# Third batch's token tiles in other PSUM banks, and LoRA passes of 64 rows in different row groups

## The diff under test

Token tile 0 of batch 2's stage 3 goes into bank 2 rather than bank 4, and the held-back tile 3, which comes last, into bank 2 behind it; tiles 1 and 2 move by a bank. The fills of the three stages become 2, 2 and 4 slices instead of 2, 3 and 3. In the fills two slices are computed one after the other, and then their two adapter passes: one has its 64 rows of weights and data in rows 0 to 63 of the array, the other a second copy in rows 64 to 127. The adapter's stacks are therefore held twice on the partitions: the A stack has eight parts and is now split one batch at a time, its product has 128 output rows, and the stack of Bm is loaded twice. In batch 0 the second spread of a bias stands behind the pair of slices 2 and 3; before, it stood between slices 3 and 4. The copy of its row on ScalarE (`last_rows`) stays behind the gate of slice 2.

```diff
--- before.py
+++ after.py
@@ -88,7 +88,7 @@
         stage_l = sb("stage_l", [P, STAGES, KT, D], F32R)
         fold = sb("fold", [P, KT, 2 * D])
         bias = sb("bias", [P, STAGES, D])
-        a_stack = sb("a_stack", [P, B * KT, 4, RANK], F32R)
+        a_stack = sb("a_stack", [P, KT, 8, RANK], F32R)
         p_stack = sb("p_stack", [P, T], F32R)
         a_raw = sb("a_raw", [P, B, KT * RANK])
         q_stack = sb("q_stack", [P, 2 * D], F32R)
...
@@ -306,7 +307,8 @@
             return bank[ENT_BANK[st // 2] + k][:, :]
 
         Y_BANK, S_BANKS, NORM_BANK = KT, 3, 3
-        FILL = ((0, 1), (2, 3, 4), (5, 6, 7))
+        FILL = ((0, 1), (2, 3), (4, 5, 6, 7))
+        HALF = 4 * RANK
         SUMS = 3 + 4 + 4
 
         def spread_bank(n):
...
@@ -325,12 +327,12 @@
 
             return amp if bb < 2 else path_t
 
-        LATE_BANK = {1: 2, 2: 0, 3: 1}
-        LAST_SLICE = {1: 5, 2: 6, 3: 7}
+        LATE_BANK = {0: 2, 1: 0, 2: 1, 3: 2}
+        LAST_SLICE = {0: 5, 1: 6, 2: 7}
 
         def is_late(b, st, i):
 
-            return b == B - 2 and st == STAGES - 1 and i in LATE_BANK
+            return (b, st) == (B - 2, STAGES - 1) and i > 0
 
         def late_after(st):
 
...
@@ -347,7 +349,7 @@
 
         def y_bank(b, st, i):
 
-            return LATE_BANK[i] if is_late(b, st, i) else Y_BANK + i
+            return LATE_BANK[i] if (b, st) == (B - 2, STAGES - 1) else Y_BANK + i
 
         def used_before(b, st, i):
 
...
@@ -389,8 +391,9 @@
             def load_stack(bb):
 
                 rows = q_pool[bass.ds(adapter[bb], 1)].rearrange("o h r c -> (o h r) c")
-                sp.dma_start(q_stack[0:2 * RANK, :].bitcast(F32), rows).then_inc(stack_in, 16)
-                for j in (2, 3):
+                for half in (0, HALF):
+                    sp.dma_start(q_stack[half:half + 2 * RANK, :].bitcast(F32), rows).then_inc(stack_in, 16)
+                for j in (2, 3, 6, 7):
                     sp.dma_start(q_stack[j * RANK:(j + 1) * RANK, :].bitcast(F32), rows[0:RANK]).then_inc(stack_in, 16)
 
             for g, (kind, l, k) in enumerate(STEPS):
...
@@ -608,6 +611,15 @@
                 stage_sum(st, k)
                 stage_high(st, k)
 
+            def adapter_high(bb):
+
+                if bb:
+                    act.wait_ge(p_mm, bb)
+                adapter = a_raw[:, bb, :].rearrange("p (k r) -> p k r", r=RANK).unsqueeze(2).broadcast_to(
+                    [P, KT, 3, RANK])
+                for half in (0, 4):
+                    nc.scalar.activation(a_stack[:, :, half:half + 3, :], adapter, ACT.Copy).then_inc(a_hi, 1)
+
             def front_high(m):
 
                 act.wait_ge(q_mm, 2)
...
@@ -616,7 +628,7 @@
 
             def p_high(bb, source):
                 act.wait_ge(p_mm, bb + 1)
-                nc.scalar.activation(p_stack[0:4 * RANK, :], source[0:4 * RANK, :], ACT.Copy).then_inc(p_hi, 1)
+                nc.scalar.activation(p_stack[:, :], source[:, :], ACT.Copy).then_inc(p_hi, 1)
 
             def x_high(bb, k):
                 act.wait_ge(x_in, bb * 16 + 16)
...
@@ -810,6 +820,7 @@
                     act.wait_ge(llo, KT)
                     act.wait_ge(col_set, 1)
                 if with_next:
+                    adapter_high(b + 1)
                     for k in range(KT):
                         x_high(b + 1, k)
                 for m in range(KT):
...
@@ -976,9 +987,15 @@
                 nc.vector.scalar_tensor_tensor(q_l[:, h * D:(h + 1) * D], bank[h][:, :], col[:, SCALE:SCALE + 1],
                                                q_h[:, h * D:(h + 1) * D].bitcast(F32), ALU.mult,
                                                ALU.subtract).then_inc(q_lo, 1)
-            dve.wait_ge(a_split, 3)
-            nc.vector.tensor_tensor(a_stack[:, :, 3, :], a_raw[:, :, :].rearrange("p b (k r) -> p (b k) r", r=RANK),
-                                    a_stack[:, :, 2, :].bitcast(F32), ALU.subtract).then_inc(a_split, 1)
+            def adapter_low(bb):
+
+                for n in range(2):
+                    dve.wait_ge(a_hi, 2 * bb + n + 1)
+                    nc.vector.tensor_tensor(a_stack[:, :, 4 * n + 3, :],
+                                            a_raw[:, bb, :].rearrange("p (k r) -> p k r", r=RANK),
+                                            a_stack[:, :, 4 * n + 2, :].bitcast(F32), ALU.subtract).then_inc(a_lo, 1)
+
+            adapter_low(0)
             dve.wait_ge(m_act, KT)
             def h_product(bb, m, place, gate):
                 dve.wait_ge(sin_done, bb * KT + m + 1)
...
@@ -1357,10 +1375,14 @@
                 for k in range(KT):
                     for n, (a, v) in enumerate(((mb_h, x_h), (mb_l, x_h), (mb_h, x_l))):
                         nc.tensor.matmul(dst, a[:, k, c], v[:, k, :], start=k == 0 and n == 0, stop=False)
+
+            def slice_adapter(bb, s, dst, half):
+
                 if s == 0:
-                    pe.wait_ge(stack_in, 48 * (bb + 1))
-                    pe.wait_ge(p_lo, bb + 1)
-                nc.tensor.matmul(dst, q_stack[:, c], p_stack[:, :], start=False, stop=True).then_inc(s_mm, 1)
+                    pe.wait_ge(stack_in, 96 * (bb + 1))
+                    pe.wait_ge(p_lo, 2 * bb + 2)
+                nc.tensor.matmul(dst, q_stack[half:half + HALF, slice_columns(s)], p_stack[half:half + HALF, :],
+                                 start=False, stop=True, tile_position=(half, 0)).then_inc(s_mm, 1)
 
             def first_slice(s):
 
...
@@ -1390,7 +1413,7 @@
 
             for k in range(FT):
                 if k == 0:
-                    pe.wait_ge(p_lo, 1)
+                    pe.wait_ge(p_lo, 2)
                 ent_step(1, k)
                 if k in SLICE_STEP:
                     first_slice(SLICE_STEP[k])
...
@@ -1406,7 +1429,7 @@
                 s = slice(i * P, (i + 1) * P)
                 dst = bank[y_bank(b, st, i)][:, :]
                 before = used_before(b, st, i)
-                if is_late(b, st, i):
+                if (b, st) == (B - 2, STAGES - 1) and i in LAST_SLICE:
                     pe.wait_ge(s_act, (B - 1) * NSLICE + LAST_SLICE[i] + 1)
                 elif before is None:
                     if i >= 2:
...
@@ -1459,9 +1482,16 @@
                     pe.wait_ge(s_act, (b + 1) * NSLICE + s - 1)
                 if b == 0 and s < S_BANKS:
                     pe.wait_ge(stage_done, 3 * KT + 1 + s)
-                if s == 1:
-                    pe.wait_ge(p_lo, b + 2)
+                if b == 0 and s == 1:
+                    pe.wait_ge(p_lo, 2 * b + 4)
                 slice_product(b + 1, s, bank[s % S_BANKS][:, :])
+
+            def next_pair(b, s):
+
+                next_slice(b, s)
+                next_slice(b, s + 1)
+                for n in range(2):
+                    slice_adapter(b + 1, s + n, bank[(s + n) % S_BANKS][:, :], n * HALF)
 
             def batch(b, with_next):
                 for st in range(STAGES):
...
@@ -1476,11 +1506,13 @@
                         if st == 0:
                             if b == 0:
                                 pe.wait_ge(stage_done, 3 * KT + 2)
-                            p_product(b + 1, p_bank(b))
-                        for s in FILL[st]:
-                            if b == 0 and s in (2, 4):
-                                spread_bias(2 + s // 4)
-                            next_slice(b, s)
+                            p_product(b + 1, p_bank(b)[:, :])
+                        if b == 0 and st == 1:
+                            spread_bias(2)
+                        for s in FILL[st][::2]:
+                            next_pair(b, s)
+                        if b == 0 and st == 1:
+                            spread_bias(3)
                         norm_product(b, st)
 
             for b in range(B):
```

More of the change, by code:

```diff
@@ L228, in build @@
         zlo = sem("zlo")
-        a_split = sem("a_split")
+        a_hi = sem("a_hi")
+        a_lo = sem("a_lo")
         p_hi = sem("p_hi")
@@ L664, in _ @@
             act.wait_ge(a_in, B * 16)
-            adapters = a_raw[:, :, :].rearrange("p b (k r) -> p (b k) r", r=RANK)
-            for j in range(3):
-                nc.scalar.activation(a_stack[:, :, j, :], adapters, ACT.Copy).then_inc(a_split, 1)
+            adapter_high(0)
             for k in range(RING, FT):
@@ L959, in p_low @@
                 dve.wait_ge(p_hi, bb + 1)
-                low = slice(2 * RANK, 3 * RANK)
-                nc.vector.tensor_tensor(p_stack[low, :], source[low, :], p_stack[low, :].bitcast(F32),
-                                        ALU.subtract).then_inc(p_lo, 1)
+                for low in (slice(2 * RANK, 3 * RANK), slice(HALF + 2 * RANK, HALF + 3 * RANK)):
+                    nc.vector.tensor_tensor(p_stack[low, :], source[low, :], p_stack[low, :].bitcast(F32),
+                                            ALU.subtract).then_inc(p_lo, 1)
             def x_low(bb, k):
@@ L1170, in batch @@
                     gain_out(b - 1, 3 if with_next else 0)
+                if with_next:
```

(9 more changed lines are left out.)

## What the kernel has to compute

```python
# B=4 batches of T=512 tokens, D=512, F=2048, L=2 layers, LoRA rank 16, 8 adapters
c   = x @ W.T + (x @ A[idx].T) @ (Bm[idx] * scalings[idx]).T      # one adapter per batch
amp = sigmoid(c @ amp_w + amp_b)
ph  = tanh(c @ ph_w + ph_b) * pi
h   = (cos(ph) + sin(ph)) * amp
for l in range(L):
    h = layer_norm(h + (h @ ent_w[l] + ent_b[l]) @ ent_pw[l] + ent_pb[l], ln3_g[l], ln3_b[l])
    mod = cos(phase[l]) + sin(phase[l])                            # 2 paths
    h = layer_norm(h + sum_p((h @ path_w[l, p] + path_b[l, p]) * mod[p]), ln4_g[l], ln4_b[l])
out = x + h
```

## Where the time went without the edit

| what | value |
|---|---|
| time, median of 3 | 435.52 us |
| the profiled execution | 435.45 us, span 433.7 us |
| TensorE matmuls busy | 422.7 us, 97% of the span |
| VectorE, ScalarE, GpSimd busy | 276.8, 248.6, 74.3 us |
| chain that ended last | PE 91%, DVE 4% |
| granted TensorE clock, 366 to 373 us | 0.76 |
| granted TensorE clock, 220 to 366 us | 1.00 |
| granted TensorE clock, 373 to 434 us | 0.96 |

### One profiled run, no edit

One profiled execution on the slowest core, in us unless ns is written; L12 is line 12 of the kernel. 1 busy time (PEld: TensorE's weight loads), 2 busy tenths in 40 slices (PEclk: granted clock), 3 DMA queues, 4 the chain that ended last, 5 costly groups with the idle time before them and its releaser, 6 DMA issues.

```text
span 433.7 us, 5223 instructions
## 1 busy us (share of the span) xinstructions
PE 422.7 (97%) x1864; PEld 341.4 (79%) x1864; DVE 276.8 (64%) x404; ACT 248.6 (57%) x405; POOL 74.3 (17%) x130
## 2 busy tenths in 40 slices
PE   8999999999999999999999999999999998999993
PEld 7888887888888887787888787888778786777882
DVE  4776996695297868634668372756828274268865
ACT  5826653685985686576645448654645584344331
POOL 3250000130021410000034310012340002610111
PEclk9999999999999999999999999999999999899998
DMA  7773664485155322000001600000220003001012
GB/s 268 259 290 105 225 229 158 156 281 174 57 193 171 104 92 97 2 0 0 2 25 50 242 1 2 0 24 2 97 97 2 0 2 98 0 2 48 0 50 97
DMA packets 12846, 40.12 MB, mean 93 GB/s; under 512 B 2322, under 2 KB 2322, under 8 KB 11796
## 3 DMA queue, kind: packets, MB, share of 16 engines
q1 hardware_dynamic: 12820, 39.78, 26.3%
HBM read 34.53 MB, written 5.24 MB: 92 GB/s over the span
## 4 chain that ended last, share of the span: by engine, by line
PE 91%; DVE 4%; issue 1%; POOL 1%; ACT 1%; DVEq 0%; POOLq 0%
PE bank L1432 36%; PE bank L1280 25%; PE bank L1359 20%; PE bank L1327 2%; PE bank L1363 2%; PE bank L1447 2%; PE bank L1267 1%; PE bank L1289 1%; DVE work L1060 1%; PE bank L1339 1%; PE bank L1450 1%; PE bank L1301 1%; PE bank L1387 1%; DVE raw L1143 1%; POOL root L504 0%
## 5 line engine op out<-in xcount | busy, mean ns | idle before, releaser
L1432 PE MATMUL bank<-h_h,stage_h 128*128 128x512 f32 x128 | 52.9, 413 | 1.9 <-DVE mod L1129 1.9
L1432 PE MATMUL bank<-h_l,stage_h 128*128 128x512 f32 x128 | 51.2, 400 | 0.0
L1432 PE MATMUL bank<-h_h,stage_l 128*128 128x512 f32 x128 | 51.1, 399 | 0.0
L1359 PE MATMUL bank<-x_h,mb_h 128*128 128x512 f32 x128 | 50.4, 393 | 0.0
L1359 PE MATMUL bank<-x_h,mb_l 128*128 128x512 f32 x128 | 49.9, 390 | 0.0
L1359 PE MATMUL bank<-x_l,mb_h 128*128 128x512 f32 x128 | 49.9, 390 | 0.0
L1098 DVE TENSOR_TENSOR fold<-bank,fold 128x512 f32<-128x512 f32 x8 | 5.5, 692 | 42.1 <-ACT fold L771 42.1
L1432 PEld LDWEIGHTS bank<-h_h,stage_h 128*128 128x128 f32 x128 | 24.4, 191 | 9.0 <-DVE mod L1129 2.3
L503 POOL TENSOR_TENSOR corr<-var,newton_a 128x2 f32<-128x2 f32 (+2 forms) x12 | 5.0, 418 | 144.9 <-DVE var L1118 144.2
L1432 PEld LDWEIGHTS bank<-h_l,stage_h 128*128 128x128 f32 x128 | 24.3, 190 | 6.7 <-issue 1.0
L1432 PEld LDWEIGHTS bank<-h_h,stage_l 128*128 128x128 f32 x128 | 24.4, 191 | 6.0
(11 more groups left out here) (222 smaller groups left out, 1049.1 us busy)
## 6 DMA issues: line engine op xcount, KB each, us to landing
raw<-in_ent SPq DMA_DIRECT2D x24, 512.0 KB, 3.9
work<-in_ent SPq DMA_DIRECT2D x8, 512.0 KB, 4.4
raw<-in_path SPq DMA_DIRECT2D x6, 512.0 KB, 4.2
raw<-in_xr SPq DMA_DIRECT2D x3, 1024.0 KB, 4.8
out<-raw SPq DMA_DIRECT2D x12, 256.0 KB, 2.5
fold<-in_ap SPq DMA_DIRECT2D x8, 256.0 KB, 5.8
amp<-in_xt SPq DMA_DIRECT2D x2, 1024.0 KB, 5.1
path_t<-in_xt SPq DMA_DIRECT2D x2, 1024.0 KB, 5.9
```

What stands on the lines that cost most here:

```text
L1359: nc.tensor.matmul(dst, a[:, k, c], v[:, k, :], start=k == 0 and n == 0, stop=False)
L1432: last = nc.tensor.matmul(dst, a, v, start=k == 0 and p == 0, stop=k == KT - 1 and p == 2)
```

## Forecast, written ahead of the run

The prediction took TensorE, busy for 97% of the span, to bound the kernel. It summed 435.5 - 3.6 (lift before batch 3) - 1.9 (pairs) + 3.5 (batch 0's stall, bias wait and low clock) = 433.5 us, range 430.8 to 436.2.

## On the chip

Change in run time: +1.6%.

The changed kernel took 442.44 us (median of 4; 440.34 to 443.14) against 435.65 us for the kernel before (433.35 to 435.8): ratio 1.0162, 95% interval 1.0129 to 1.0195. The profiled execution took 442.63 us, its span is 440.9 us against 433.7: 7.2 us more.

What follows compares the result with a forecast made beforehand.

Steps and rivals of the forecast that it cites:

- the stall of batch 0: Batch 0, second bias spread behind the pair of slices 2 and 3: TensorE stands still 2.0 us for gate, absolute value and copy.
- 12 pairs replace 24 adapter passes: Adapter passes of 0.23 us: if both halves run at once a pair saves one pass, 2.7 us in all; 1.9 us counted.
- gaps opened by the weight loads: Half-row adapter passes: no overlap, or weight loads opening gaps, was part of the slower case; the saving of 1.9 us drops out.
- its slower time: No pair saving, batch 0's stall with the low clock in full (3.9 us), two further waits of 0.5 us: 436.8 us.
- 0.3 us for the bias columns: Batch 0, norm product behind the second bias spread: waits about 0.3 us more for the bias columns on VectorE.
- The low clock behind it: Behind batch 0's stall, as long as the one lifted: low clock expected three times in four, 1.2 us lost.
- The lift before batch 3: Token tile 0 in bank 2 ends TensorE's wait, about 2.0 us, and the low clock behind it, 1.6 us: 3.6 us won.
- later gates cost nothing elsewhere: Outside batch 0, later gates delay the norm chain by 1.4 to 2 us, but TensorE reaches its sum later: counted as nothing.

## Afterwards

### Why the prediction was wrong

The forecast was 433.5 us, within 1%; the kernel took 442.44 us, 1.6% slower. The main cause is that adapter passes of 64 rows stand alone or in pairs between matmuls of 128 rows, and that each such place costs TensorE about 0.41 us for changing the row grouping and back: 3.1 us for the 8 lone passes of batch 0 and 1.9 us net for the 12 pairs, 5.0 us together. The forecast had counted 1.9 us won there, so this makes 6.9 of the 8.9 us between forecast and outcome. A second cause made the kernel slower by as much, 5.4 us, but 3.5 of it were foreseen: a stall in batch 0 with a low clock behind it. Against both, 3.7 us were won before batch 3. With all adapter passes at 128 rows in the changed kernel's order, the profiled execution took 437.79 us against 442.63. (Kernels with full passes in that order sum both copies of the LoRA term; they were run for their times.) With the stall of batch 0 taken out of both, the change to 128 rows took the kernel from 437.18 us to 434.2 (the lone passes) and to 432.37 (the pairs too).

- The term that failed first: "12 pairs replace 24 adapter passes", if both halves run at once, counted as 1.9 us saved out of 12 x 0.23 = 2.8 (the prediction has 2.7). The overlap is real: with both passes in the same row group a pair took 0.66 us instead of 0.43. But the pass it saves (0.23 us) is less than the 0.41 us of going to 64 rows and back. A fill with its norm product took 6.77 us with full passes and 6.93 with a pair. The sign was wrong: 1.9 us lost. That the size is the same is chance.
- The term that was left out: batch 0's eight passes also became 64 rows wide, since they go through the same function, and they have no partner. Each took 0.43 us instead of 0.23, and mostly the matmuls behind it 0.22 us more. 3.1 us, none of it in the sum. The prediction named gaps opened by the weight loads as part of a slower time, and such gaps came, but there it counted them as no saving, not as a loss: its slower time was 436.8 us.
- A rule that would have warned stands in the Trainium skill, TensorEngine Tiling (Array Packing), Key Properties: changing the tiling mode, and not just the tile, drains TensorE. This case's trace agrees: three starts 0.31, 0.44 and 0.33 us apart around a lone pass, against 0.23. Between the two passes of a pair, which change only the tile, there is no such gap: both together took 0.51 us from the first start to the last end, and one alone 0.50.
- The stall of batch 0 was foreseen in place and size: the second bias spread stands behind gate, absolute value and row copy, 2.0 us forecast, 2.1 measured, and 0.3 us for the bias columns, as forecast. The low clock behind it was under-sized: 1.2 us were counted (three in four of 1.6), from the eight matmuls of the old stall. In the profile it lay on the bias spread (1.62 us, or 1.00 without the stall), the norm product (2.04, or 1.10) and stage 2 (12.65, or 11.20): 3.0 us. Together 5.4 us, where 3.5 were forecast. With the row copy ahead of the gate, stall and low clock both went, and the kernel took 437.18 us.
- The lift before batch 3 was right: 3.6 us forecast, and 3.7 read between the norm products around it (21.34 us before, 17.64 with the tiles' banks alone moved). That kernel took 431.97 us, 0.54% less than the unchanged kernel beside it, which had the higher mean clock in 15 of its 23 executions and so less to win back in them.
- That later gates cost nothing elsewhere held: with the row copy first and full passes, all the rest of the change in place, the kernel took 432.37 us.

The terms make 3.1 + 1.9 + 5.4 - 3.7 = 6.7 us of the 440.9 - 433.7 = 7.2 between the two spans. About 0.2 us more lie before the first lone pass and behind batch 3's first norm product, 0.2 in batch 0's new order (with row copy first and full passes the four batches up to that norm product took 0.5 us more than with the tiles alone moved, 0.3 of it the wait for the bias columns, which is counted above), and the rest is rounding.

### What to carry to other kernels

Count row-tiled matmuls by the number of places where TensorE leaves and re-enters the 128-row grouping, not by the passes they overlap: here a place cost 0.41 us and one overlapped pass gave 0.23, so by an estimate from these two numbers at least two passes would have to be saved in one place, which no run tried, and a lone narrow pass is a pure loss. When a helper is shared, follow the change to every caller; here the callers that were not its purpose lost more (3.1 us in 8 passes) than those that were (1.9 us in 12 pairs). When a short operation on another engine used to be covered by work between a producer and its consumer, and that work is moved, read the engine's whole queue up to it; one line moved ahead in that queue took back 5.3 us.

### What the runs showed of the hardware

- Weights were not loaded ahead across a change of the row grouping: a load of 128 rows behind matmuls of 128 rows began 0.22 us ahead of its own matmul, while the load of a 64-row pass, and the first load of 128 rows behind it, began with their matmuls. A second pass in the same 64 rows cost 0.23 us, as much as a full pass.
- A stall of TensorE of about 2 us seems to be followed by a low clock in some executions only. The kernel before, with a stall of 1.87 us, took 433.0 to 433.7 us in 21 of 42 further executions and 435.3 to 436.1 in the other 21, with mean clocks of 0.996 to 0.997 and 0.991 to 0.992. That the difference is the low clock behind the stall fits the clocks; only an execution with the low clock was traced. In the changed kernel's profile the stretch of 8 us behind the stall was granted 0.57 (1.00 is 2.4 GHz, and half of it, 1.2 GHz, the lower level); a wait of 0.3 us left the clock at 1.00.
- The first 10 us vary by more than 1 us from one execution to the next, whatever the change: the first long row of matmuls (84 in the chain) began between 8.37 and 9.68 us in the eight traced executions. That fits the spread of about 1 us among executions of the kernels without a stall (431.06 to 432.38 us with only the tiles moved), but no kernel was traced twice.
- Fewer columns alone cost nothing: the product of the A stack, with 64 columns of weights before and 128 after, took 1.86 and 1.87 us for its eight matmuls, and the matmuls around it keep their pace in both. Only the number of rows brought the gaps.
